# A three-direction recurrent scan: images innermost in the split image, single columns as pieces, and a written-out opening

### What is the reference?

```python
def _gru_step(x, h, wih, whh):
    gi = x @ wih.T
    gh = h @ whh.T
    ir, iz, i_n = jnp.split(gi, 3, axis=-1)
    hr, hz, h_n = jnp.split(gh, 3, axis=-1)
    r = jax.nn.sigmoid(ir + hr)
    z = jax.nn.sigmoid(iz + hz)
    n = jnp.tanh(i_n + r * h_n)
    return (1.0 - z) * n + z * h
...
            def step(h, xr):
                xi = xr.transpose(0, 2, 1).reshape(b * L, c)
                out = _gru_step(xi, h, wih, whh)
                ctx = out.reshape(b, L, c).transpose(0, 2, 1)
                h_new = jnp.tanh(_conv1d(ctx, cw, cb)).transpose(0, 2, 1).reshape(b * L, c)
                return (h_new, ctx)
...
    m = jnp.mean(g, axis=(2, 3, 4), keepdims=True)
    s = jnp.var(g, axis=(2, 3, 4), keepdims=True)
    return ((g - m) / jnp.sqrt(s + eps)).reshape(v.shape)
```

### What does the change do?

`x_rows` is stored as [part, row, column, image], where it was [part, row, column pair, image, column of the pair]; `x_norm` holds two images interleaved. A ring of the rim is cut into two single columns and four rows, where two columns were one piece or two halves. Each input product waits for the pieces that its own line meets, where it waited for every piece handed out in earlier blocks. The first steps have a written order on each engine, ahead of the list of blocks. ScalarE scales weights itself, where it waited for GpSimd's scaled copy in the first six units; GpSimd takes four units into a copy of its own, and VectorE takes the other two. The reduction of the second weight peaks stands before the normalisation on VectorE, seven warming products are run at the end of the preparation (four before), and the loop runs 16 times over one step (8 times over two before). The combination's weights are split in block (14, 1), (4, 0) before.

```diff
 def ring_pieces(i):
...
-    return rows + [Cells((top, middle), (width - 2, width)), Cells((middle, end), (width - 2, width))]
+    lo, end, width = 2 * i, H - 2 * i, W - 2 * i
+    columns = [Cells((lo, end), (col, col + 1)) for col in (width - 1, width - 2)]
+    rows = [Cells((row, row + 1), (0, width - 2)) for row in (lo, end - 1, lo + 1, end - 2)]
+    return columns + rows
...
+def pieces_until(rows, cols):
+
+    return max(n + 1 for n, cells in enumerate(PIECES) if cells.meets(rows, cols))
...
 UNITS = POOL_UNITS + DVE_UNITS
-UNITS_IN_BLOCK = {(0, 2): ("conv 2",), (1, 0): ("rec 2",), (4, 0): ("comb",)}
-CORE_ON_ACT = {(0, 1): (5,), (0, 2): (6, 7)}
-CORE_ON_DVE = {(0, 0): (0,), (0, 1): (1, 2), (0, 2): (3, 4)}
...
-        x_rows = sb("x_rows", [C, 2, H, W // 2, B, 2], f16)
+        x_rows = sb("x_rows", [C, 2, H, W, B], f16)
...
+            .rearrange("p (e h w o) -> p e h w o", e=B // 2, h=H, o=2)
         w32 = stored[:, 4 * half:4 * half + 2 * BLOCKS * C].bitcast(f32).rearrange("p (n c) -> p n c", n=BLOCKS)
 
...
+        def blocks(eng, block, start):
+
+            for t in range(1, UNROLLED):
+                for j in range(DIRS):
+                    if (t, j) >= start:
+                        block(t, j)
+            with eng.Fori(UNROLLED, STEPS - 1) as t:
                 for j in range(DIRS):
                     block(t, j)
-            with eng.Fori(0, PAIRED) as i:
-                for part in range(2):
-                    pair_column[0] = i * -1 + PAIRED - part, part
...
                 pool.wait_ge(w_scaled, unit + 1)
                 pool.wait_ge(w_hi_done, unit + 1)
-                nc.gpsimd.tensor_tensor(out=merged(w_parts[:, LO, lo:hi, :]), in0=merged(w32[:, lo:hi, :]),
+                nc.gpsimd.tensor_tensor(out=merged(w_parts[:, LO, lo:hi, :]), in0=w_scaled32[:, unit, :],
                                         in1=merged(w_parts[:, HI, lo:hi, :]), op=ALU.subtract) \
...
             def weights_hi(unit):
                 n, lo, hi = unit_blocks(unit)
-                if unit < len(POOL_UNITS):
-                    act.wait_ge(w_scaled, unit + 1)
-                    nc.scalar.activation(w_parts[:, HI, lo:hi, :], w32[:, lo:hi, :], ACT.Copy) \
-                        .then_inc(w_hi_done, 1)
-                else:
-                    act.wait_ge(scale_done, 2)
-                    nc.scalar.activation(w_parts[:, HI, lo:hi, :], w32[:, lo:hi, :], ACT.Copy,
-                                         scale=w_scale[:, n:n + 1]).then_inc(w_hi_done, 1)
+                act.wait_ge(scale_done, 1 if n < SET_GROUPS[0][1] else 2)
...
+            def opening():
+                gates(0, 0)
+                new_value(0, 0)
+                gates(1, 0)
+                context_hi(0, 0)
+                new_value(1, 0)
+                for b in ACT_NORMED[0:2]:
+                    normalise(b, strip)
+                context_hi(1, 0)
+                normalise(ACT_NORMED[2], strip)
+                hidden(0, 0)
+                hidden_hi(0, 0)
+                x_hi(FIRST_COLS[0], 2)
+                weights_hi(UNITS.index("in 2"))
+                hidden(1, 0)
+                hidden_hi(1, 0)
+                gates(0, 1)
+                x_hi(FIRST_ROWS[3], 2)
+                x_hi(FIRST_COLS[1], 2)
+                gates(2, 0)
...
             spread()
+            weights_lo(UNITS.index("conv 1"))
             variance()
+            sets_peak(1)
             shift()
             for b in dve_normed:
                 normalise(b, edges)
-            sets_peak(1)
-            for b in dve_normed[0:2]:
-                normalise(b, strip)
-            x_lo(FIRST_RING[0])
+            normalise(dve_normed[0], strip)
...
             weight_scales(1)
-            x_lo(FIRST_RING[1])
-            for b in dve_normed[2:]:
-                normalise(b, strip)
-            for cells in FIRST_RING[2:4]:
-                x_lo(cells)
...
+            def opening():
+                blend(0, 0)
+                for b in dve_normed[1:3]:
+                    normalise(b, strip)
+                context_lo(0, 0)
+                blend(1, 0)
+                for b in dve_normed[3:]:
+                    normalise(b, strip)
+                context_lo(1, 0)
+                weights_lo(UNITS.index("rec 1"))
+                hidden_lo(0, 0)
+                x_lo(FIRST_COLS[0])
+                weights_lo(UNITS.index("in 2"))
+                hidden_lo(1, 0)
+                reset_hidden(0, 1)
+                tanh_argument(0, 1)
+                z_times_h(0)
+                x_lo(FIRST_ROWS[3])
...
                 def x_parts(part):
                     if k == 2:
-                        pair, one = column_cells(s)
-                        return x_rows[:, part, :, pair, :, one]
-                    return x_rows[:, part, line(k, s), :, :, :].rearrange("p v b w -> p v w b")
-
+                        return x_rows[:, part, :, line(k, s), :]
+                    return x_rows[:, part, line(k, s), :, :]
+
+                if isinstance(s, int) and s < UNROLLED:
+                    if k == 2:
+                        column = line(k, s)
+                        needed = pieces_until(slice(0, H), slice(column, column + 1))
+                    else:
+                        needed = pieces_until(slice(line(k, s), line(k, s) + 1), slice(0, W))
+                    if first:
+                        unit_ready(f"in {k}")
...
                 for gate in range(2):
-                    out = lines(rz_bank[k][:, gate * COLS:(gate + 1) * COLS])
-                    passes(out, k, gate, x_parts, HI, start=gate == 0)
-                    last = passes(out, k, gate, x_parts, LO, stop=first and gate == 1)
+                    passes(halves[gate], k, gate, x_parts, HI, start=gate == 0)
+                    if not first:
+                        passes(halves[gate], k, gate, x_parts, LO)
+                if first:
+                    pe.wait_ge(x_lo_done, needed)
+                    for gate in range(2):
+                        last = passes(halves[gate], k, gate, x_parts, LO, stop=gate == 1)
                 if first:
                     last.then_inc(rz_ready[k], 1)
...
                     hidden_products(k, s)
                 k, s = lagged(t, j, -1)
-                if isinstance(t, int) and 0 < t < UNROLLED:
-
-                    pe.wait_ge(x_lo_done, splits_before(t, j))
-                if is_first(s) and k == 1:
-                    pe.wait_ge(x_lo_done, 2)
-                elif is_first(s) and k == 2:
-                    pe.wait_ge(x_lo_done, len(FIRST_RING))
-                if isinstance(s, int) and s == 0:
-                    unit_ready(f"in {k}")
                 if exists(s):
                     input_products(k, s)
...
+            def opening():
+                input_products(0, 0)
+                input_products(1, 0)
+                input_products(0, 1)
+                unit_ready("conv 0")
+                convolution(0, 0)
+                unit_ready("conv 1")
+                convolution(1, 0)
+                unit_ready("rec 0")
+                hidden_products(0, 1)
+                input_products(2, 0)
+                input_products(1, 1)
+                unit_ready("rec 1")
+                hidden_products(1, 1)
+                unit_ready("conv 2")
+                convolution(2, 0)
+                input_products(2, 1)
```

More of the change, by code:

```diff
@@ L57, in __init__, with meets @@
         self.rows, self.cols = slice(*rows), slice(*cols)
+    def meets(self, rows, cols):
+        return (self.rows.start < rows.stop and rows.start < self.rows.stop
+                and self.cols.start < cols.stop and cols.start < self.cols.stop)
 def ring_pieces(i):
[L62 to L68, removed]
@@ L83, in pieces_of_blocks @@
         for n, cells in enumerate(ring_pieces(i)):
-            found[divmod(first + n, DIRS)] = [cells]
+            found.setdefault(divmod(DIRS * (2 * i - 2) + n, DIRS), []).append(cells)
     return found
 SPLIT_IN_BLOCK = pieces_of_blocks()
[L91 to L97, removed]
+PIECES = AHEAD_PIECES + [cells for block in sorted(SPLIT_IN_BLOCK) for cells in SPLIT_IN_BLOCK[block]]
@@ L540, in steps @@
                 if exists(before[1], STEPS - 2):
-                    if starting:
-                        hidden(*before)
                     hidden_hi(*before)
-            gates(0, 0)
-            blocks(act, steps)
+            def opening():
[18 more added lines that the diff above has]
+                gates(2, 0)
+                new_value(2, 0)
+                weights_hi(UNITS.index("conv 2"))
+                new_value(0, 1)
+                context_hi(2, 0)
+                normalise(ACT_NORMED[0], core)
+                gates(1, 1)
+                context_hi(0, 1)
+                for b in ACT_NORMED[1:]:
+                    normalise(b, core)
+                hidden(2, 0)
+                hidden_hi(2, 0)
+                weights_hi(UNITS.index("rec 2"))
+            opening()
```

(24 more changed lines are left out.)

120 lines of the change are left out of this document (50 added, 70 removed).

### What does the profiler show before the change?

How to read it: one execution, slowest core, us unless ns; L and a number is a source line. 1 busy time by engine, 2 the same in 40 slices (tenths; PEclk the granted TensorE clock), 3 DMA queues, 4 the chain that set the end, 5 groups by cost and what they waited for, 6 DMA issues and landing times.

```text
span 377.6 us, 7679 instructions
## 1 busy us (share of the span) xinstructions
PE 339.0 (90%) x2718; PEld 265.1 (70%) x2718; DVE 294.2 (78%) x776; ACT 258.2 (68%) x584; POOL 14.3 (4%) x28
## 2 busy tenths in 40 slices
PE   0356869997999999999999999999999999999995
PEld 0113647776777777777888888888888888884442
DVE  1817577987888888889888888888888888887432
ACT  4557566777777777777777777777777777775700
POOL 2560000000000000000000000000000000000000
PEclk9996878999999999999999999999999999999999
DMA  7800000000000000000000000000000000000554
GB/s 305 348 0 1 3 0 2 0 2 0 3 1 2 2 1 2 2 1 2 2 1 2 0 0 0 0 0 0 0 0 0 0 0 0 0 0 2 167 143 136
DMA packets 10212, 10.63 MB, mean 28 GB/s; under 512 B 464, under 2 KB 8784, under 8 KB 10192
## 3 DMA queue, kind: packets, MB, share of 16 engines
q1 hardware_dynamic: 10192, 10.36, 8.0%
HBM read 6.16 MB, written 4.19 MB: 27 GB/s over the span
## 4 chain that ended last, share of the span: by engine, by line
PE 69%; DVE 16%; ACT 7%; issue 2%; POOL 2%; DMA 2%; POOLq 0%; SPq 0%; ACTq 0%
PE rz_bank L806 19%; PE conv_bank L806 13%; PE rz_bank L809 9%; PE n_bank L806 8%; PE conv_bank L809 7%; ACT rz L481 4%; PE n_bank L809 4%; DVE npre L692 2%; DVE context L685 2%; DVE npre L704 2%; DVE ctx_store L697 2%; DVE x_rows L610 2%; DVE nval L677 2%; DVE rz L715 2%; DVE h_parts L709 2%
## 5 line engine op out<-in xcount | busy, mean ns | idle before, releaser
L806 PE MATMUL conv_bank<-ctx_store,w_parts 128*128 (+1 forms) x558 | 108.8, 276 | 2.2 <-issue 2.2
L806 PE MATMUL rz_bank<-x_rows,w_parts 128*128 128x256 f16 (+1 forms) x384 | 84.7, 283 | 12.0 <-DVE x_rows L610 11.6
L806 PE MATMUL rz_bank<-h_parts,w_parts 128*128 128x256 f16 x372 | 77.5, 276 | 0.0
L481 ACT ACTIVATE rz<-rz_bank,descale 128x512 f32<-128x512 f32 x96 | 66.0, 687 | 16.0 <-PE rz_bank L806 8.0
L493 ACT ACTIVATE nval<-npre 128x256 f32<-128x256 f32 x93 | 38.7, 416 | 54.7 <-DVE npre L704 54.7
L692 DVE SCALAR_TENSOR_TENSOR npre<-n_bank,descale,rz 128x256 f32<-128x256 f32 x93 | 45.0, 484 | 33.9 <-ACT rz L481 33.9
L809 PE MATMUL conv_bank<-ctx_store,w_parts 128*128 (+1 forms) x279 | 67.4, 277 | 0.0
L806 PEld LDWEIGHTS conv_bank<-ctx_store,w_parts 128*128 128x128 f16 x558 | 55.2, 99 | 11.2 <-issue 2.5
L498 ACT ACTIVATE hval<-conv_bank,biases,descale 128x256 f32<-128x256 f32 x93 | 52.3, 562 | 11.9 <-PE conv_bank L806 11.1
L806 PEld LDWEIGHTS rz_bank<-x_rows,w_parts 128*128 128x128 f16 x384 | 37.7, 98 | 28.1 <-DVE x_rows L610 21.1
L809 PE MATMUL rz_bank<-x_rows,w_parts 128*128 128x256 f16 (+1 forms) x192 | 54.3, 283 | 0.0
(11 more groups left out here) (91 smaller groups left out, 413.1 us busy)
## 6 DMA issues: line engine op xcount, KB each, us to landing
x<-x_dram SPq DMA_DIRECT2D x8, 512.0 KB, 8.4
out_dram<-x_rows SPq DMA_DIRECT2D x8, 512.0 KB, 3.2
ctx_store<-weights_dram SPq DMA_DIRECT2D x3, 576.0 KB, 5.0
ctx_store<-weights_dram SPq DMA_DIRECT2D x1, 192.0 KB, 12.1
biases<-biases_dram SPq DMA_DIRECT2D x1, 2.0 KB, 11.7
```

The lines of the kernel that those rows point to most:

```text
L481: nc.scalar.activation(rz[k][:].rearrange("p g c -> p (g c)"), rz_bank[k][:], ACT.Sigmoid, scale=gate_scale(k)).then_inc(sig_done[k], 1)
L806: last = nc.tensor.matmul(out, w_block(HI, k, n), parts(hi_or_lo), start=start, stop=stop and hi_or_lo == LO, skip_group_check=True)
```

### How long did it take before?

| what | before |
|---|---|
| time, median of 3 runs | 380.04 us (379.86 to 380.16) |
| time of the profiled execution | 380.04 us |
| span of its trace | 377.6 us |
| PE busy | 339.0 us (90%), 2718 matmuls |
| DVE busy | 294.2 us (78%) |
| ACT busy | 258.2 us (68%) |
| POOL busy | 14.3 us (4%) |
| chain that ended last, by engine | PE 69%, DVE 16%, ACT 7% |

### What happened to the run time?

Change in run time: -7.2%.

The changed kernel takes 352.42 us (median of 4 runs, 352.25 to 353.54) beside 380.1 us for the kernel before: a ratio of 0.9278 (95% interval 0.9258 to 0.9298), 27.7 us less. The forecast was 366 us, 360 at the lowest: the direction was right, the gain about twice what was said.

The account below looks back on a forecast made before the run. TensorE was taken to bound the loop, but not alone the part before it. Gains of 2.5 (preparation), 3.5 (opening), 4 (unrolled steps) and 4 us (dense operands) sum to 14 off 380: 366 us, between 360 and 373.

Parts of the forecast that it names:

- Preparation: Before the first gate: fewer weight units on GpSimd and no ScalarE wait for its copies bring the scale earlier; 2.5 us.
- Unrolled steps: Steps before the loop: input products waiting only for their own pieces remove most of 12.0 us idle; 4 us counted.
- serial chain through gates and blends: In the unrolled steps: this chain stays when the waits go, so only 4 us of 12.0 us idle is counted.
- Opening: First steps: right-to-left input products no longer block ready work, TensorE's stalls and lower clock shrink; 3.5 of some 14 us.
- Dense operands: Input passes of two directions in 31 steps: nine take 0.98 us, not 1.07; at most 5.6 us, 4 taken.
- The way to the other side: Strided writes and single-column pieces slow VectorE in 15 unrolled steps, loop ends cost more over 16 rounds: 391 us; slower 0.05.

### Why was the prediction too small?

ScalarE's gate activations, one for each step of each direction, mark the stretches used here: up to the first is the preparation, from the first to the seventh the opening, from the 10th to the 46th lie 12 unrolled steps, from the 46th to the 94th the 16 steps of the loop.

The main cause of the gain is that TensorE's input products no longer wait for pieces of the image that they do not read: putting the old wait back into the changed kernel alone takes 364.2 us in place of 352.4, 11.7 of the 27.7 us. The second is that the normalisation's scale no longer stands behind GpSimd's weight work: the first gate comes at 24.82 us in place of 33.13.

**Preparation, forecast 2.5 us, measured 8.3: the step that failed first.** The forecast read one wait, VectorE's 4.97 us for the scale from GpSimd, and took half of it. That wait was the last link of a longer chain, and hid two more. First, GpSimd came to the scale straight from its six weight units, at 27.15 us, 3.28 us after the variance was ready. The units had kept it from 11.01 us on, and 6.0 us of that were its own waits for ScalarE's HI parts, while ScalarE waited 9.8 us in four pieces for GpSimd's scaled weights: the two engines held each other up. Second, the variance itself was late, since it needs ScalarE's statistics of one image, which were finished only at 20.94 us; they are at 15.67 us now. In the changed kernel GpSimd starts the scale at 20.05 us and waits 1.03 us for the variance.

The parts, as far as they were measured: with ScalarE scaling for itself alone, GpSimd starts the scale at 23.49 us and the kernel takes 3.8 us less; giving two units back to GpSimd in the changed kernel moves the scale from 20.05 to 22.50 us and costs 2.8 us. Of the 1.0 us between 23.49 and 22.50, 0.9 are GpSimd's waits for ScalarE, 1.89 us with the scaling alone and 1.03 in the changed kernel with six units, where ScalarE's weights stand in another order. The last 1.2 us lie between `x_shift` and the first gate, now 3.09 us (21.73 to 24.82) and before 4.30 (28.83 to 33.13). They were not taken apart: the second reduction of weight peaks now stands ahead of the normalisation and not behind it, one strip less is normalised on VectorE ahead of the first piece, and the first input product starts on its HI part alone.

VectorE and GpSimd were in each other's way too. In the kernel before, two small operations of VectorE fell into GpSimd's work and ended with it; in the changed kernel (second rows) the same two run alone:

```profile
21.50 0.91 POOL L390 TENSOR_TENSOR w_parts<-ctx_store,w_parts 128x384 f16<-128x384 f32 x1 [1.59 <-ACT w_parts L437]
22.37 0.82 POOL L385 TENSOR_TENSOR ctx_store<-ctx_store,w_scale 128x384 f32<-128x384 f32 x1
...
21.77 0.66 DVE L582 TENSOR_TENSOR dev<-dev 128x8 f32<-128x8 f32 x1
22.47 0.75 DVE L583 TENSOR_TENSOR dev<-dev,meanvar 128x8 f32<-128x8 f32 x1
```

```profile
18.92 0.17 DVE L588 TENSOR_TENSOR dev<-dev 128x8 f32<-128x8 f32 x1
19.12 0.17 DVE L589 TENSOR_TENSOR dev<-dev,meanvar 128x8 f32<-128x8 f32 x1
```

0.66 and 0.75 us against 0.17: the variance came 1.07 us later for it. In the kernel before that cost nothing by itself, since GpSimd reached the scale 3.28 us after the variance. The Trainium skill, "SBUF — State Buffer", section "Who interferes with whom", says that a VectorE instruction with two SBUF inputs contends with a GpSimd instruction that reads SBUF; the rows agree, and no run here isolates it.

**Unrolled steps, forecast 4 us, measured 13.3: the larger error.** The step that failed was to size the gain by the idle time charged to the wait, 12.0 us over the whole kernel, and to keep most of that back for a serial chain through gates and blends. Both halves were wrong. The chain follows at TensorE's pace: the changed kernel's unrolled step is 8.85 us, that of its loop 8.84, with VectorE busy 48.46 of 50 us. And idle time shows a stall too small, since a matmul's modelled busy time overlaps the next one's: the 12 steps of the kernel before took 11.1 us longer than 12 of its loop (119.51 against 108.40), and only 6.2 us in them are charged to waits for pieces. TensorE's timeline of the kernel before:

```profile
106.46 0.27 PE L806 MATMUL n_bank<-h_parts,w_parts 128*128 128x256 f16 x1
107.07 0.28 PE L806 MATMUL rz_bank<-x_rows,w_parts 128*128 128x256 f16 x1 [0.34 <-DVE x_rows L610]
...
109.92 0.27 PE L806 MATMUL n_bank<-h_parts,w_parts 128*128 128x256 f16 x1
110.18 0.29 PE L806 MATMUL rz_bank<-x_rows,w_parts 128*128 128x256 f16 x1
```

Passes are 0.11 us apart when nothing waits. The first pair is 0.61 apart: 0.50 us lost, 0.34 charged. The second is 0.26 apart: 0.15 lost, nothing charged. The count of matmuls has no such blind spot: 408 in 50 us before the loop against 451 in it is 9.93 us a step against 8.98, which over 12 steps is 11.4 us. The forecast had both numbers and used the smaller evidence.

The 13.3 us of these 12 steps, by runs that each add to the one before: with the narrower wait alone on the kernel before they take 112.27 us in place of 119.51 (7.2 less; the whole kernel gains 10.6, of which 3.7 in the opening); with each ring's columns first and up to a block earlier 109.52 (2.8 less); with the layout and ScalarE's scaling besides 107.26 (2.3 less; the scaling alone leaves them at 119.52); in the changed kernel 106.17 (1.1 less). That last part is put down to the combination's weights, split in another block, and was not tried alone: in the block where they were split two gates are 4.08 us apart, where 3.0 is usual, and in the changed kernel that gap is gone.

**Opening, forecast 3.5 us, measured 1.2 (2.1 with the three gates behind it).** The mechanism was named rightly, TensorE's stalls and the lower clock behind them, and the narrower wait alone on the kernel before gave 3.7 us here (24.97 us in place of 28.65). The rest of the change lost most of it again: with columns first and earlier the opening takes 26.82 us, and in the changed kernel TensorE waits 3.48 us for a single row piece that VectorE reaches late, with a granted clock of 0.50 from 48.8 to 51.5 us behind it. With that piece split one block earlier, the kernel takes 348.6 us, 3.9 less than the changed one. Against a kernel with the layout, the waits, the order and the scaling, but the old opening and six units on GpSimd (357.65 us), the written order as it stands gains nothing in these blocks (27.43 us beside 27.06).

**Dense operands, forecast 4 us, measured 4.1 by themselves, partly by luck.** With the change's whole layout alone the kernel takes 375.7 us, 3.05 us less in the loop and 1.2 in the 12 unrolled steps. The forecast had kept 1.6 of its 5.6 us back because the serial chain might become the limit; what held the gain back was that the unrolled steps still waited for pieces. With these waits gone the layout and ScalarE's scaling bring 2.3 us there, so some 5.3 us in the changed kernel. But dense alone, without two images side by side, takes 396.3 us, since the pieces are then written one float16 at a time.

**The way to the other side**, a time of 391 us, named two costs that did not come, and neither of its prices, 0.4 us a step and 0.8 us a loop end, came from a row. Strided writes and single-column pieces did not slow VectorE: 192 elements are split in 352 ns with either layout, and the normalisation of 840 elements takes it 713 ns in both kernels (ScalarE 1148 ns in place of 1078). Twice as many loop ends cost nothing: the 16 steps take 141.51 us in the changed kernel and 141.48 us with the new layout in the old loop of 8 rounds.

### What carries over to other kernels?

Size a stall by the rate, matmuls started in equal stretches against the stretch that runs freely, and not by the idle time charged to a wait; and where one count stands for many pieces, wait for the piece that is read, and hand pieces out in the order in which readers need them. A wait of an engine for a scalar is the end of a chain: follow it back through the engines that were late before it, and look for the limit that stands ready behind it. After an early stage was reordered, look for the one wait that is left, since a single piece, moved by one block, was worth 3.9 us here (352.4 to 348.6 us).

### What was not expected of the hardware?

- Writing float16 singly, 16 bytes apart, costs three times as much as in pairs at that distance: pieces of 192 elements took 1051 ns on ScalarE and 1017 on VectorE, against 364 and 352 ns with two images side by side; written side by side but read 4 KB apart they took 525 and 476. The Trainium skill, "SBUF — State Buffer", section "Door 1: The DMA port swizzle", says that full bandwidth needs at least two accesses to the same 16-byte line. The writes agree: one value in each line is slow, two are not.
- In the kernel before, the nine input passes took 1.07 us in the two directions that read rows, and 0.98 us in the third, which read a column with the same step of 4 bytes between images: from 248.72 to 249.70 us. So the step itself is not the cost. The rows were read as column pairs, columns, images, the column as rows and images; whether the third dimension or the second pass over the same bytes costs the 0.09 us was not tried.
- Three warming products fewer ahead of the first step changed neither the first gate (24.82 us) nor, beyond the intervals, the time.
